# One plain unit instead of two ahead of the Strassen units, and product 2 of the first one moved forward, behind a down step

### Which function is being tuned?

```
# x: 1024 tokens x 512 features, one sequence
h    = x + mamba2(rmsnorm(x, ln1_w), ...)           # 8 chunks of 128 tokens, 4 heads
mlp  = (silu(h2 @ gate_w.T) * (h2 @ up_w.T)) @ down_w.T      # h2 = rmsnorm(h, ln2_w); 1792 hidden features
x    = layernorm(x + h + mlp)
ffn  = (silu(x @ W_gate.T) * (x @ W_up.T)) @ W_down.T        # 1376 hidden features
x    = layernorm(x + ffn)
```

### Which lines change?

One unit fewer is plain: `PLAIN` goes from 2 to 1, so there are two plain steps and 25 Strassen units. The first Strassen unit runs its products in the order 1, 2, 5, 6, 7, 3, 4, with the second down step between 1 and 2, where product 2 waits for the copy of product 1. The lists of ScalarE and VectorE ahead of the Strassen loop are put in a new order; the loops themselves stay.

```diff
-PLAIN = 2
+PLAIN = 1
 STEPS = 2 * PLAIN
...
             load_down(H, H, 0)
-            load_pair(U0 + 2, IN_PAIRS + 2, 0)
             load_down(H + 1, H + 1, 1)
             load_unit(PLAIN)
-            load_pair(U0 + 3, IN_PAIRS + 3, 1)
-            load_down(H + 2, H + 2, 0)
-            load_down(H + 3, H + 3, 1)
             load_unit(PLAIN + 1)
...
# TensorE
             down_step(0)
-            gate_up(2)
-            down_step(1)
-            gate_up(3)
-            down_step(2)
             for u in range(PLAIN, UNITS):
...
                 product1(u, half)
+                if u == PLAIN:
+
+                    down_step(STEPS - 1)
+                    pe.wait_ge(p1_rdy, 1)
+                    product2(u, half)
                 product5(u, half)
                 product6(u, half)
-                product2(u, half)
+                if u > PLAIN:
+                    product2(u, half)
...
                 product7(u, half)
-                if u == PLAIN:
-                    down_step(STEPS - 1)
-                else:
+                if u > PLAIN:
                     down(u - 1, 0, CPH if u < UNITS - 1 else CPH // 2)
...
# ScalarE
-                if u < 2 * PLAIN:
-                    act.wait_ge(step_used, 2 * (u - PLAIN + 1))
-                else:
-                    act.wait_ge(down_used, u - 2 * PLAIN + 1)
+                act.wait_ge(step_used, STEPS)
+                wait(act, down_used, u - 2 - PLAIN + 1)
+                if u == PLAIN:
+                    act.wait_ge(o_ps, NCH)
...
             square_hid(NCH - 1)
+            round_raw(PLAIN, 0)
             gated_step(1)
             h2_hi(NCH - 1)
+            round_sums(PLAIN, 0)
             round_t(0, 0)
-            gated_step(2)
             round_t(0, 1)
-            round_raw(PLAIN, 0)
             round_raw(PLAIN, 1)
-            gated_step(3)
-            round_sums(PLAIN, 0)
...
# VectorE
             gated_mul(0)
-            pair_rest(0, U0 + 2)
             gated_rest(0)
             step_down_rest(1)
             h2_lo(NCH - 2)
             hidden(NCH - 1)
             h2_norm(NCH - 1)
+            weight_sums(PLAIN, 0)
+            raw_rest(PLAIN, 0)
             gated_mul(1)
-            pair_rest(0, U0 + 3)
             gated_rest(1)
-            step_down_rest(2)
             h2_lo(NCH - 1)
             token_sums(0, 0)
-            gated_mul(2)
             token_sums(0, 1)
-            gated_rest(2)
-            step_down_rest(3)
-            weight_sums(PLAIN, 0)
+            sums_rest(PLAIN, 0)
+            rest_t(0, 0)
+            rest_t(0, 1)
             weight_sums(PLAIN, 1)
-            rest_t(0, 0)
-            raw_rest(PLAIN, 0)
-            gated_mul(3)
-            rest_t(0, 1)
-            gated_rest(3)
             raw_rest(PLAIN, 1)
-            sums_rest(PLAIN, 0)
             sums_rest(PLAIN, 1)
```

More of the change, by code:

```diff
@@ L1127, in gated_step @@
                     act.wait_ge(y_rdy, NCH)
-                elif c == 2:
-                    act.wait_ge(o_ps, NCH)
                 act.wait_ge(gated_rdy, c + 1)
```

### What did one profiled run look like?

The page is one execution under the profiler, slowest core; times in us unless marked ns, Lnnn a source line. Parts: engine busy times, 40 slices in busy tenths (PEclk is TensorE's granted clock), DMA queues, the critical chain, the costliest instruction groups (busy, mean ns, idle before and its releaser), DMA issues.

```text
span 552.4 us, 8848 instructions
## 1 busy us (share of the span) xinstructions
PE 531.0 (96%) x3282; PEld 466.7 (84%) x3282; DVE 445.1 (81%) x630; ACT 330.6 (60%) x521; POOL 126.0 (23%) x199
## 2 busy tenths in 40 slices
PE   8999996999899999999999999999999999999993
PEld 7786675776688899999999999999999988999982
DVE  4896869587678889977997899879978998978855
ACT  5778755645555555665458656665586665575642
POOL 4889484357210000000050000000500000230003
PEclk9999999899999999999999999999999999999998
DMA  7233020300310342233333222333332224322502
GB/s 264 82 114 116 3 93 0 115 1 0 115 39 0 125 150 81 104 115 115 116 114 115 77 61 92 116 116 116 114 115 88 89 81 148 113 85 74 204 2 76
DMA packets 12861, 51.72 MB, mean 94 GB/s; under 512 B 1681, under 2 KB 1681, under 8 KB 9746
## 3 DMA queue, kind: packets, MB, share of 16 engines
q1 hardware_dynamic: 12818, 51.16, 26.9%
HBM read 49.05 MB, written 2.10 MB: 93 GB/s over the span
## 4 chain that ended last, share of the span: by engine, by line
PE 87%; DVE 5%; POOL 4%; issue 2%; ACT 2%; POOLq 0%; DVEq 0%; ACTq 0%
PE bank L520 26%; PE bank L522 26%; PE bank L521 26%; PE bank L527 2%; DVE xbc L1294 2%; PE bank L676 1%; PE bank L633 1%; PE bank L637 1%; PE bank L623 1%; POOL dv L417 1%; POOL dv L424 1%; PE bank L619 1%; PE bank L613 1%; PE bank L643 0%; POOL dv L423 0%
## 5 line engine op out<-in xcount | busy, mean ns | idle before, releaser
L471 POOL TENSOR_SCALAR rstd<-mv 128x1 f32<-128x1 f32 x16 | 6.2, 389 | 359.1 <-DVE mv L1597 358.1
L520 PE MATMUL bank<-t_hi,pair_hi 128*128 128x256 f32 x276 | 78.1, 283 | 2.2 <-issue 0.9
L522 PE MATMUL bank<-t_hi,pair_lo 128*128 128x256 f32 x276 | 77.4, 280 | 0.0
L521 PE MATMUL bank<-t_lo,pair_hi 128*128 128x256 f32 x276 | 77.3, 280 | 0.0
L520 PE MATMUL bank<-down_hi,g_hl 128*128 128x512 f32 x196 | 76.8, 392 | 0.1
L522 PE MATMUL bank<-down_hi,g_hl 128*128 128x512 f32 x196 | 76.7, 392 | 0.0
L521 PE MATMUL bank<-down_lo,g_hl 128*128 128x512 f32 x196 | 76.7, 391 | 0.0
L520 PE MATMUL bank<-act_hi,pair_hi 128*128 128x512 f32 (+1 forms) x204 | 73.5, 360 | 0.0
L522 PE MATMUL bank<-act_hi,pair_lo 128*128 128x512 f32 (+1 forms) x204 | 70.1, 344 | 0.0
L521 PE MATMUL bank<-act_lo,pair_hi 128*128 128x512 f32 (+1 forms) x204 | 69.9, 343 | 0.0
L1021 ACT ACTIVATE down_hi<-down_raw 128x1024 fp32r<-128x1024 f32 (+1 forms) x23 | 24.0, 1042 | 71.4 <-PE bank L522 71.4
(11 more groups left out here) (194 smaller groups left out, 1370.8 us busy)
## 6 DMA issues: line engine op xcount, KB each, us to landing
raw<-in_units SPq DMA_DIRECT2D x24, 1024.0 KB, 4.7
down_raw<-in_downs SPq DMA_DIRECT2D x22, 512.0 KB, 3.3
pair_raw<-in_pairs SPq DMA_DIRECT2D x14, 512.0 KB, 3.3
resid<-in_x SPq DMA_DIRECT2D x8, 256.0 KB, 5.2
down_raw<-in_firsts_w SPq DMA_DIRECT2D x8, 256.0 KB, 3.3
out<-resid SPq DMA_DIRECT2D x8, 256.0 KB, 3.3
ln_b<-in_ln SPq DMA_DIRECT2D x1, 256.0 KB, 4.2
down_raw<-in_downs SPq DMA_DIRECT2D x1, 256.0 KB, 2.9
```

The source lines that it names most:

```text
L471: pool.tensor_scalar(rstd[:, t:t + 1], mv[:, t, 1:2], EPS, None, ALU.add)\
L520: pe.matmul(dst, w_hi, m_hi, start=start, stop=False, skip_group_check=shared)
L521: pe.matmul(dst, w_hi, m_lo, start=False, stop=False, skip_group_check=shared)
L522: return pe.matmul(dst, w_lo, m_hi, start=False, stop=stop, skip_group_check=shared)
```

### What were the times without the change?

| | |
|---|---|
| time, median of 3 runs | 554.22 us (552.89 to 554.77) |
| the profiled execution, time | 554.11 us |
| its span | 552.4 us |
| mean granted TensorE clock | 0.990 |
| busy: TensorE, VectorE, ScalarE, GpSimd | 96%, 81%, 60%, 23% |
| share of TensorE in the chain that ended last | 87% |
| start of the first down step (L520) | 160.04 us |
| start of product 1 of the first Strassen unit | 179.33 us |

### What did the forecast say?

TensorE works almost without a gap, so the time follows its own work plus every wait the change opens. Sum: -1.0 - 0.9 + 7.0 + 1.8 = +6.9 us, giving 561.0 us, range 557.5 to 563.0 us.

### What happened to the run time?

New time over old: 1.0163, so slower.

| | before | after |
|---|---|---|
| time, median of 6 runs | 554.27 us (552.89 to 554.77) | 562.83 us (561.52 to 565.11) |
| ratio after to before | | 1.0163, 95% interval 1.0146 to 1.0181 |
| span of the profiled execution | 552.4 us | 561.2 us |
| mean granted clock | 0.990 | 0.987 |
| busy: TensorE, VectorE | 531.0, 445.1 us | 531.9, 450.8 us |

The account below looks back on a forecast made before the run.

Parts of the forecast that it names:

- the sign: Whole kernel: slower, with chance 0.91; faster had 0.05 and within 0.3% had 0.04.
- the long wait: TensorE ahead of product 2, after the second down step: idle 7.0 us, from near 167.0 to near 174.0 us.
- The work saved: TensorE's gate and up matmuls: 48 wide (11.1 us) replaced by 84 narrow (10.0 us), 1.0 us less.
- The wait for the remainder pair_lo: TensorE's wait for pair_lo goes as product 2 follows product 1: 0.70 us by its row, 0.9 with lost overlap.
- VectorE's list from the last norm: VectorE: norm from near 157.3 to 159.0 us, weight sums done at 172.3 us; rounding and copy add 1.6 us.
- The low clock behind the wait: TensorE after the wait: work at about half pace, granted clock 0.50 as after a 5.05 us gap, 1.8 us more.
- The step that failed: New product order: sum counted pair_lo's wait gone (0.9 us) and product 2's wait added (7.0 us), none ahead of products 7 or 3.

### Why the prediction had the sign and the long wait right and the size too small

The prediction added up to +6.9 us and 561.0 us; measured were +8.6 us in the medians (554.27 to 562.83 us), and +10.0 us in the profiled pair between the first down step and the end of the second unit after the two plain steps.

**The cause of the slower kernel.** The plain unit that went gave TensorE 16.4 us of work (48 + 24 wide matmuls, of 512 columns, at 0.228 us). The Strassen unit in its place takes 1.1 us less of TensorE and more of VectorE, which had 445.1 us of work and now has 450.8 us. Past its first product the first Strassen unit can go on only when VectorE has made its sums and remainders, and what hid that work is gone. From the first down step to the first Strassen product that had to wait, TensorE had 20.9 us of its own work before and 7.2 us after. TensorE then stood idle for 7.0 us. That the wait is VectorE's is shown by two runs. With the token sums cut to 8 of 128 columns VectorE's list was 2.0 us shorter and the wait 2.4 us. With ScalarE's copy of product 1, the item that ended the wait, simply moved ahead, TensorE waited 2.6 us ahead of product 5 and 2.9 us ahead of product 3 instead, and the kernel took 562.76 us against 562.83 us. The first of these waits ended with VectorE's token remainders, the second with a VectorE sum. That sum stood behind sums that waited 3.15 us for the next unit's weights, and their transfer was issued 0.1 us after VectorE's last remainder had freed the buffer.

**The work saved (right, 1.0 us said, 1.1 us by the measured pace).** 48 wide matmuls became 84 narrow ones, of 256 columns; at 0.228 and 0.117 us from start to start these are 10.9 and 9.8 us. The wait for the remainder pair_lo ahead of product 5, which the prediction put at 0.9 us with the lost overlap, went as well.

**The long wait (right, 7.0 us said, 7.1 us measured).** The prediction walked down VectorE's list from the last norm, then through the rounding of S3 and S4 and the copy. It said that TensorE would go on at 174.0 us; it went on at 173.2 us, in a profiled execution that was 1.0 us ahead already at the first down step. From that step on this is 14.0 us said and 14.1 us measured. Two small slips are in it: the norm was to start 0.5 us earlier and did so by 0.2 us, counted from the first down step, and VectorE's durations as listed end at 172.45 us and not at 172.3 us.

**The low clock behind the wait (right in kind, 1.8 us said, 2.3 to 2.4 us measured).** For about 24 matmuls after the wait the granted clock was 0.50, its level of 1.2 GHz, and they took 5.24 us instead of 2.82 us (24 at 0.117). With the wait filled by matmuls that nobody reads, product 2 started no earlier, the clock stayed 1.00, and from the first down step to the down matmuls of the second Strassen unit the kernel took 32.27 us instead of 34.60 us, 2.3 us less. The size had been taken from the matmuls after a 5.05 us wait earlier in the kernel, where it was 3.5 us at half pace. The low clock lasted longer here, for 5.1 us.

**The step that failed: the new order's own waits were left out of the sum (2.0 us, and 0.3 us in the next unit).** The prediction counted what moving product 2 took away and not what it laid bare. In the old order product 2 stood between products 6 and 7, and the down step between 7 and 3. Each covered a round trip to another engine: ScalarE's copy of product 6 out of its bank, which has to be made before product 7 adds to that bank, and VectorE's sum of products 5 and 7, which the source has product 3 wait for. (Product 3 itself adds to the bank of product 5, which is copied earlier; the sum reads the bank that product 4 adds to. No run has product 3 wait for the copy alone.) In the new order TensorE stood 0.94 and 1.01 us longer than at its pace ahead of products 7 and 3, and a further 0.3 us ahead of the next unit's product 5. With the old order put back and one plain unit, the two waits were gone, the long wait stayed (7.0 us), and the same stretch took 32.04 us, 2.6 us less (561.20 us in the median).

The sum, in the profiled pair: -1.1 - 0.9 + 7.1 + 2.4 + 2.0 + 0.3 is +9.8 us, and 10.0 us were measured between the first down step and the end of the second unit of 256 features after the plain steps. The 0.2 us that are left are about what follows late, by 0.1 us each, behind the first matmuls of products 7 and 3. The changed kernel's profiled execution had gained 1.0 us ahead of that stretch and 0.3 us behind it. The 1.0 us is within the scatter of single executions: the five other kernels with one plain unit, whose lists are the same up to there, reached the first down step between 158.91 and 160.83 us. The medians give +8.6 us.

**What the runs leave open.** Single times scatter by 2 to 3 us, and each of the parts of 2 us is seen in its stretch of one trace; between the medians (561.2 to 562.8 us) the intervals overlap. With the copy of product 1 moved ahead the stretch from the first down step to the down matmuls of the second Strassen unit was 2.2 us shorter, and the median did not move; why is not shown. With VectorE's sum for product 3 moved ahead as well it hardly shrank further (32.4 to 32.2 us), and new waits for VectorE's items came up in the next unit, 0.9 us and 1.85 us. No list of VectorE that starts the preparation ahead of the last norm, where VectorE waits 1.7 us, was tried, and no second buffer for the raw weights. The new lists of ScalarE and VectorE were not tried apart from the plain unit that went.

### What carries over to other kernels?

Before work is taken off the busiest engine, ask what that work was hiding: read how long the other engines need for the next stage's data and compare it with what is left on the busiest one between the two points. When products are put in another order, list for each whether it waits for another engine's work on the one directly ahead of it; each such pair costs the round trip, here 1 us. An operation that ends a wait is worth moving only if what comes next on TensorE is ready too; otherwise most of the wait comes up again at the next product. And look at what the late engine frees: here the next unit's transfer started when VectorE's list had ended, so the list held back the unit behind it too.

### What was unexpected of the hardware?

After a wait of practically the same length, 2.56 and 2.54 us ahead of product 5, the granted clock fell in one execution and not in another. In the kernel with ScalarE's copy of product 1 moved ahead:

```profile
172.00:174.00 2.00, 2.00 (x12) 2.00 (x11) 1.48 (x3) 1.06 (x1) 0.00 (x0) 0.50 0.22 25
```

In the kernel with VectorE's sum for product 3 moved ahead too, whose lists are the same up to product 5:

```profile
172.00:174.00 2.00, 2.00 (x17) 2.00 (x18) 1.59 (x3) 0.98 (x1) 0.00 (x0) 1.00 0.00 0
```

12 matmuls against 17 in the same 2 us. The Trainium skill, page "TensorE: Matmul & The Clock Gate", Part 1, says of the slow matmuls at a start that their number varies from run to run for one kernel. These two traces, behind a wait in the middle, are in line with that: 14 slow matmuls or so in the one, and none there in the other, whose clock fell only at 187.35 us, 1.5 us after TensorE had gone on behind a wait of 1.85 us. So a price of the clock behind one short wait is better given as a range. Over the 7.1 us wait of the changed kernel it had fallen by the time that product 2 started.
